# A decoder block on eight cores: the last group of heads gets its own division of work between VectorE, GpSimd and TensorE

## The chip, the cores and the metric

The kernel runs on one Trainium2 chip, on all 8 of its cores. Two cores share one of four sequences: both compute the whole attention and the two layers after it for their sequence, and each does the last layer for one half of the tokens. No core talks to another. The metric is the device time in microseconds (us) of the slowest core, from start to end of one execution; the span of a core, from its first to its last instruction, is a little shorter.

Each core has five engines with a queue each: TensorE (PE, matmuls, with weight loads shown as PEld), VectorE (DVE), ScalarE (ACT), GpSimd (POOL) and SyncE (SP, which starts the transfers). An engine runs its queue in order and waits at semaphores; GpSimd touches only the on-chip memory SBUF, while VectorE and ScalarE also read and write PSUM, the eight banks that matmuls write to.

## The reference

Three layers, each followed by a layer norm of the sum with its input. The first, in which the change lies, is a gated slot attention: per head (16 heads of 128 keys, 128 slots, 128 values, 256 tokens)

```
q, k, v = silu(short_conv(x @ W));  w = l2norm(silu(short_conv(x @ Ww)))
g = log_sigmoid(x @ Wf1 @ Wf2);  beta = sigmoid(x @ Wb)
for each token t:
    Sk = Sk * exp(g) + k (beta*w)^T          # 128 x 128
    Sv = Sv * exp(g) + (beta*w) v^T
    a  = softmax(q . Sk * 128**-0.5)         # over the 128 slots
    o  = a . Sv
o = rmsnorm(o) * norm_w * sigmoid(gate);  y = o @ Wo
```

The second layer picks one of four small networks per token by its token id, the third mixes two of six for the whole sequence.

## The kernel before

The 16 heads are worked in four groups of four (`body(h, ...)` on each engine, h = 0 to 3), 4 heads x 256 tokens = 1,024 columns, with slots or keys on the 128 partitions. The walk over the tokens is replaced by eight levels l = 1 to 8: blocks of 2^(l-1) tokens in the left half of a pair act on the right half, with products of decays (`lev`, level 1 in `pre` and `bw_t`) that are doubled from level to level. In a group there follow on each other:

- **Logits.** GpSimd doubles the decays (`update(l)`, L1521 and L1529, two instructions a level), ScalarE keeps the other half of them (`keep`, L1057), gathers left suffixes (`gather_q`, L1093, which waits for that level's update) and left keys (`gather_k`, L1008), TensorE multiplies keys and queries (`a_level`, L712), turns the suffixes (`t_level`, L730), ScalarE copies them out (`copy_rt`, L1085), VectorE masks the products (`mask`, L1273), TensorE forms the logits of the level (`s_level`, L749), VectorE scales them (`scale`, L1292) into `tm_t`, and GpSimd adds them to `s_t` (`add`, L1552) for levels 1 to 7; VectorE adds level 8 in halves (L1317).
- **Softmax.** TensorE transposes `s_t` (L774), VectorE takes row maxima (L1322), ScalarE does eight exponentials (L1122), TensorE transposes these back (L783), VectorE and ScalarE copy one half each to `a_t` (L1328 and L1125; semaphores `ats`).
- **Weights.** The probabilities are scaled with each level's decays, 512 columns a level: VectorE does places 1, 3 and 5 of the order `W_ORDER` (`scaled_probs`, L1300, two halves each), GpSimd the other five (L1571). TensorE forms the base product and eight level products (`near_tiles`, L797, and L824, L828 for levels 7 and 8) into the banks `WB`; VectorE puts them together in `ws_t` (L1340, L1348), ScalarE places them (L1140), with level 7 (L1143) and level 8 (L1146) apart.
- **Outputs.** TensorE multiplies weights and values (L843, L846); squares (ACT L1154), sums (DVE L1372), an argument (L1377), logarithm and exponential (ACT L1160, L1162), the normed outputs in two halves (DVE L1380); TensorE turns them (L866), VectorE gates them (L1391) to `og_t`.
- **Output product.** `og_t` times `Wo` (`wo_product`, L672), which VectorE adds to the residual (`wo_add`, L1258). In group h the product of group h-1 is done, right after the outputs.

In groups 0 to 2 each engine also does the projections and short convolutions of the next group between these steps (PE L566, DVE L1203). Group 3, the last, has none of that. Its own output product comes after it (`last_wo_product`, in the order of `HALF_ORDER`, second half first), then some matmuls whose results are unused (`keep_warm`), the first layer norm, the two other layers. The order on every engine is that in which the code is written; nothing reorders it.

Of the kernel before, what the change touches and what calls it, by code (L numbers as in the profile page):

```python
# [26 lines left out]
ALU = mybir.AluOpType  # L27
# [21 lines left out]
W_ORDER = (3, 2, 5, 4, 6, 1, 7, 8)  # L49
W_SMALL = 6  # L50
# [14 lines left out]
AP_VECTOR = (1, 3, 5)  # L65


def pool_products(h, k):
    return (8 - len(AP_VECTOR)) * h + sum(j not in AP_VECTOR for j in range(1, k + 1))


def vector_products(h, k):
    return len(AP_VECTOR) * h + sum(j in AP_VECTOR for j in range(1, k + 1))

HALF_ORDER = (1, 0)
VALUE_STEPS = (0, 2, 5, 7)
# [65 lines left out]
def build(nc, a):  # L142
# [203 lines left out]
    sas = sem("level_added")  # L346
    la = sem("last_level_added")
# [240 lines left out]
    def _(pe):  # L588
# [73 lines left out]
        def wo_product(h, bank):  # L662
            pe.wait_ge(d_wo[h % 2], 16 * (h // 2 + 1))
            pe.wait_ge(ogs, 2 * (h + 1))
            for i in range(TB):
                for s in range(NS):
                    mm = wo_matmul(h, bank[:, i * D:(i + 1) * D], i, s)
            mm.then_inc(wo_d, 1)
# [7 lines left out]
        def last_wo_product(banks):  # L676
            pe.wait_ge(d_wo[(G - 1) % 2], 16 * ((G - 1) // 2 + 1))
            for n, half in enumerate(HALF_ORDER):
                pe.wait_ge(ogs, 2 * (G - 1) + n + 1)
                for i in range(TB):  # L680
                    for s in range(half * HP, (half + 1) * HP):
                        mm = wo_matmul(G - 1, banks[i][:, 0:D], i, s, HALF_ORDER[0] * HP, (HALF_ORDER[1] + 1) * HP - 1)
# [3 lines left out]
        def body(h, par, n, last, ahead):  # L686
# [7 lines left out]
            def wo_pieces():  # L694
                if not last:
                    pe.wait_ge(cvt, 3 * HP * CONV_PIECES * (h + 2))
                wo_product(h - 1, TP[1] if last else J[1])
# [70 lines left out]
            piece(ORDER[LEVELS + 1])  # L768

            pe.wait_ge(rts, 7 * h + 7)  # L770
            for i in range(NBLK):
                if i % 4 == 0:
                    pe.wait_ge(la, 2 * h + i // 4 + 1)
                mm = nc.tensor.transpose(TP[i // 4][:, i % 4 * P:(i % 4 + 1) * P], s_t[:, i * P:(i + 1) * P], ident)  # L774
                if i % 4 == 3:
                    mm.then_inc(st_d, 1)
            piece(2 * T_V)

# [14 lines left out]
            def near_tiles(bank, stationary, moving, width):  # L793
                for i in range(NBLK):
# [11 lines left out]
            for k, l in enumerate(W_ORDER, 1):  # L806
                if k in AP_VECTOR:
# [3 lines left out]
                if k in (2, 3):  # L811
                    pe.wait_ge(mxs, 2 * h + 2)
                elif 4 <= k <= 7:
                    pe.wait_ge(wsl, 7 * h + k - 3)
                elif k == 8:
# [15 lines left out]
                if k == 5:  # L831
# [19 lines left out]
            if not is_first(h):  # L851
# [11 lines left out]
            for n, half in enumerate(HALF_ORDER):  # L863
# [137 lines left out]
    def _(act):  # L1001
# [43 lines left out]
        def body(h, par, n, last, ahead):  # L1045
# [66 lines left out]

            if not last:
# [28 lines left out]
            act.wait_ge(w_d, 9 * h + 8)  # L1142
            nc.scalar.activation(wd_t[0:P // 2, :].rearrange("p (i t) -> p i t", t=P)[:, :, P // 2:P],  # L1143
                                 WB[7][0:P // 2, :].rearrange("p (i t) -> p i t", t=P // 2), ACT.Copy).then_inc(w7s, 1)
            act.wait_ge(w_d, 9 * h + 9)
            nc.scalar.activation(wx_t[:, :], WB[8][:, :], ACT.Copy).then_inc(wxs, 1)  # L1146
# [12 lines left out]
            act.wait_ge(ras, h + 1)  # L1159
            nc.scalar.activation(rarg, rarg, ACT.Ln).then_inc(rls, 1)  # L1160
            act.wait_ge(rls, h + 1)
            nc.scalar.activation(rr, rarg, ACT.Exp, scale=-0.5).then_inc(rss, 1)  # L1162
# [46 lines left out]
    def _(dve):  # L1209
# [28 lines left out]
        def first_logits(h):  # L1238
            dve.wait_ge(qkb, h + 1)
            dve.wait_ge(bws, h + 1)  # L1240
            for half in HALF_ORDER:
                nc.vector.tensor_tensor(s_t[:, half * HC:(half + 1) * HC], SP_[half][:, :],
# [432 lines left out]
```

## Time and profile before

| | us |
|---|---|
| median of 3 runs | 299.77 (299.51 to 326.95) |
| the profiled execution | 299.56 |
| its slowest core, core 6, span | 297.8 |
| shortest and longest span of the 8 cores | 293.9, 297.8 |
| busy on core 6: PE, DVE, ACT, POOL | 272.0, 214.3, 198.8, 148.4 |
| group 3 on core 6: start of its levels, of the softmax's transposes, of the outputs, of its own output product | 209.7, 231.0, 248.4, 256.2 |

The profile's page shows engine times for the slowest core; a busy PE is not a PE at its peak, since matmuls are pipelined. The clock that TensorE was granted is told as a share of full speed: 1.00 is 2.4 GHz, 0.50 is 1.2 GHz. The stretch from about 210 us to 256 us is that of group 3; what comes before is three groups of another make-up, and what comes after is not touched by the change.

### The profile page before, as it was taken

How to read it: one execution, taken by the hardware profiler on the slowest of the kernel's cores; microseconds unless marked ns; L12 is line 12 of the kernel's file. 1: busy time of each engine (PE TensorE's matmuls, PEld its weight loads, DVE VectorE, ACT ScalarE, POOL GpSimd, SP SyncE). 2: the span in 40 equal slices, each digit the busy share in tenths (PEclk: the TensorE clock that was granted, in tenths of full speed). 3: DMA queues.
4: the chain of work that ended last, by engine and by line, in shares of the span. 5: the costliest groups of instructions: out<-in, count | busy, mean ns of one | idle time of the engine just before them, and what ended most of it. 6: DMA issues, size and time to landing. Idle time of an engine off the chain costs nothing. (4 is left out here: it accounts for less than half of the span.)

```text
span 297.8 us, 6747 instructions; the slowest of 8 cores (293.9 to 297.8 us)
## 1 busy us (share of the span) xinstructions
PE 272.0 (91%) x2620; PEld 229.2 (77%) x2620; DVE 214.3 (72%) x456; ACT 198.8 (67%) x352; POOL 148.4 (50%) x123
## 2 busy tenths in 40 slices
PE   6999799999899899999999999999977898999593
PEld 5687677898788578979877898888766697878492
DVE  1378588995789999858989997699935645635462
ACT  1178989858878986589988948889873616223160
POOL 0003079931693996309698841595998350000000
PEclk9999999999999999999999999999999799999979
DMA  6949462222202202311030000003920000000000
GB/s 157 311 131 244 139 241 74 70 73 70 73 4 72 72 3 71 99 48 71 0 144 0 2 3 0 2 2 109 334 103 0 2 2 2 0 0 1 0 3 18
DMA packets 6256, 20.49 MB, mean 69 GB/s; under 512 B 832, under 2 KB 1360, under 8 KB 5968
## 3 DMA queue, kind: packets, MB, share of 16 engines
q1 hardware_dynamic: 6224, 20.05, 21.9%
q8 instruction: 21, 0.34, 0.5%
q14 instruction: 11, 0.09, 0.1%
HBM read 19.90 MB, written 0.15 MB: 67 GB/s over the span
## 5 line engine op out<-in xcount | busy, mean ns | idle before, releaser
L1203 DVE SCALAR_TENSOR_TENSOR pre<-j,taps_t,pre 128x255 f32<-128x255 f32 (+2 forms) x192 | 77.4, 471 | 16.5 <-ACT pre L957 16.5
L566 PE MATMUL j<-x_t,wts 128*128 128x256 f32 x232 | 57.3, 392 | 5.5 <-DVE pre L1203 3.6
L566 PEld LDWEIGHTS j<-x_t,wts 128*128 128x128 f32 x232 | 43.7, 196 | 15.2 <-issue 10.0
L1552 POOL TENSOR_TENSOR s_t<-s_t,tm_t 128x512 f32<-128x512 f32 x28 | 36.0, 1287 | 21.6 <-DVE tm_t L1292 21.4
L957 ACT ACTIVATE pre<-j,taps_t 128x256 f32<-128x256 f32 x64 | 26.6, 470 | 14.5 <-PE j L566 14.5
L1571 POOL TENSOR_TENSOR ap_t<-a_t,lev 128x512 f32<-128x512 f32 x16 | 21.1, 1343 | 27.3 <-ACT a_t L1125 27.3
L749 PE MATMUL s<-am_t,rt_t 128*128 128x128 f32 x224 | 29.7, 276 | 0.8 <-issue 0.8
L1292 DVE TENSOR_TENSOR tm_t<-s,lev 128x512 f32<-128x512 f32 x28 | 19.3, 689 | 13.2 <-PE s L749 12.9
L749 PEld LDWEIGHTS s<-am_t,rt_t 128*128 128x128 f32 x224 | 27.4, 192 | 1.4 <-DVE am_t L1273 0.6
L1588 POOL TENSOR_TENSOR sm<-sm 128x2 f32<-128x2 f32 (+1 forms) x3 | 2.0, 656 | 50.6 <-DVE sm L1411 50.6
L1085 ACT ACTIVATE rt_t<-t 128x512 f32<-128x512 f32 x28 | 16.5, 590 | 15.0 <-PE t L730 15.0
L1529 POOL TENSOR_TENSOR lev<-lev 128x512 f32<-128x512 f32 x20 | 24.7, 1234 | 0.0
L1504 POOL TENSOR_TENSOR pre<-pre,beta_b 128x1024 f32<-128x1024 f32 x4 | 11.0, 2760 | 24.8 <-DMA beta_b<-beta_scratch 24.4
L1521 POOL TENSOR_TENSOR lev<-lev 128x512 f32<-128x512 f32 x20 | 22.8, 1139 | 0.0
L1057 ACT ACTIVATE lev<-lev 128x1024 f32<-128x1024 f32 x20 | 22.5, 1123 | 0.0
L1093 ACT ACTIVATE a_t<-lev 128x512 f32<-128x512 f32 x24 | 15.3, 638 | 6.1 <-POOL lev L1529 5.0
L712 PEld LDWEIGHTS m<-pre,ap_t 128*64 128x64 f32 x384 | 13.1, 137 | 7.3 <-issue 5.1
L730 PE MATMUL t<-cst,a_t 128*128 128x128 f32 x96 | 15.6, 285 | 2.8 <-ACT a_t L1093 1.5
L1008 ACT ACTIVATE ap_t<-pre 128x512 f32<-128x512 f32 x24 | 15.2, 632 | 2.6 <-PE m L712 2.6
L712 PE MATMUL m<-pre,ap_t 128*64 128x64 f32 x384 | 16.5, 228 | 0.0
L1273 DVE TENSOR_TENSOR am_t<-m,cst 128x512 f32<-128x512 f32 x24 | 16.3, 681 | 0.0
L962 ACT ACTIVATE pre<-pre 128x1024 f32<-128x1024 f32 x16 | 16.2, 1054 | 0.1
(207 smaller groups left out, 582.1 us busy)
## 6 DMA issues: line engine op xcount, KB each, us to landing
wts<-in_w_proj SPq DMA_DIRECT2D x16, 512.0 KB, 4.7
wts<-in_w_mix SPq DMA_DIRECT2D x1, 2259.0 KB, 10.5
wts<-in_w_low SPq DMA_DIRECT2D x8, 256.0 KB, 3.3
beta_b<-beta_scratch SPq DMA_DIRECT2D x4, 512.0 KB, 5.9
wo_t<-in_w_o SPq DMA_DIRECT2D x4, 512.0 KB, 8.1
pre<-in_w_ctx SPq DMA_DIRECT2D x1, 1024.0 KB, 8.2
cst<-in_consts SPq DMA_DIRECT2D x1, 608.0 KB, 10.7
lev<-in_w_setup SPq DMA_DIRECT2D x1, 272.0 KB, 7.6
```

The lines of the kernel that those rows point to most:

```text
L566: mm = nc.tensor.matmul(out, wts[:, o:o + P], x_t[:, c * T:(c + 1) * T], start=(c == 0), stop=(c == DC - 1))
L712: mm = nc.tensor.matmul(out[q * PT:(q + 1) * PT, b * PT:(b + 1) * PT], left_tile(kl_t, b, q, l), right_tile(queries, b, q, l), start=True, ...
L749: mm = nc.tensor.matmul(out[:, b * P:(b + 1) * P], buf(rt_t, l)[:, b * P:(b + 1) * P], buf(am_t, l)[:, b * P:(b + 1) * P], start=True, sto ...
L957: nc.scalar.activation(pt(par, which)[:, s * T:(s + 1) * T], J[i % 2][:, j * T:(j + 1) * T], ACT.Copy, scale=tap_col(h, s, which, TAPS - 1 ...
L1057: nc.scalar.activation(kept_pair(l, u), kept_pair(l - 1, u), ACT.Copy).then_inc(kpt, 1)
L1085: nc.scalar.activation(buf(rt_t, l), TP[l % 2][:, :], ACT.Copy).then_inc(rts, 1)
L1203: nc.vector.scalar_tensor_tensor(y[:, n:T], J[i % 2][:, j * T:(j + 1) * T - n], tap_col(h, s, which, TAPS - 1 - n), y[:, n:T], ALU.mult, A ...
L1292: nc.vector.tensor_tensor(compact(buf(tm_t, l), l), compact(SP_[l % 2][:, :], l), decay, ALU.mult).then_inc(sms, 1)
L1521: nc.gpsimd.tensor_tensor(halves(p_of(par, l), u)[:, :, 1, :], hp[:, :, 1, :], hp[:, :, 0, u - 1:u].to_broadcast([P, N // (2 * u), u]), AL ...
L1529: nc.gpsimd.tensor_tensor(halves(q_of(par, l), u)[:, :, 0, :], halves(qv, u)[:, :, 0, :], hp[:, :, 1, u - 1:u].to_broadcast([P, N // (2 * ...
L1552: nc.gpsimd.tensor_tensor(dst, dst, src, ALU.add).then_inc(sas, 1)
L1571: nc.gpsimd.tensor_tensor(compact(ap_t[:, k % APS * HALF:(k % APS + 1) * HALF], l), right(a_t[:, :], l), p_right(par, l), ALU.mult).then_i ...
```

## The change

In the last group alone:

- VectorE writes the diagonal logits to the PSUM banks `J` in place of `s_t`, and adds the levels 1 to 7 there itself, in halves of 128x256, between mask and scale; GpSimd adds nothing in this group. ScalarE copies the left tokens of level 8 from `J` to `s_t` (two halves), VectorE adds level 8 into the right ones.
- The output product of group 2 moves from behind the outputs into the softmax: one half of it ahead of the transposes of the logits, one half behind them, in bank `SP_[1]`; VectorE adds it ahead of its copy to `a_t`.
- Level products come in the order 3, 2, 5, 7, 8, 4, 6, 1 (before 3, 2, 5, 4, 6, 1, 7, 8); VectorE also scales place 7, so that each of VectorE and GpSimd has four. Values are turned behind place 3. VectorE, not ScalarE, places level 7; ScalarE copies level 8 ahead of its placing.
- The norm's argument, logarithm, exponential and normed outputs are done by halves, first half first, and so are the turns and the last output product.

In all groups VectorE sums the numerators by halves, the first ahead of the copy to `a_t`, scales the first halves of its three places ahead of the second ones, and in groups 0 to 2 does the last taps ahead of the product of queries and keys. In group 2 the residual's add (of group 1's product) goes ahead of the normed outputs. No transfer is added, taken away or moved.

VectorE from the mask of level 6 to the end of group 3's logits, before (am_t is a masked product, tm_t a scaled level, s_t the logits in SBUF):

```order
L1273 TENSOR_TENSOR am_t<-m,cst 128x512
L1292 TENSOR_TENSOR tm_t<-s,lev 128x512
L1273 TENSOR_TENSOR am_t<-m,cst 128x512
L1292 TENSOR_TENSOR tm_t<-s,lev 128x512
L1279 COPY am_t<-m 128x512
L1292 TENSOR_TENSOR tm_t<-s,lev 128x512 x2
L1317 TENSOR_TENSOR s_t<-s_t,tm_t 128x2x128 x2
```

and now (j is the pair of PSUM banks):

```order
L1317 TENSOR_TENSOR am_t<-m,cst 128x512
L1348 TENSOR_TENSOR j<-j,tm_t 128x32x8 x2
L1336 TENSOR_TENSOR tm_t<-s,lev 128x512
L1317 TENSOR_TENSOR am_t<-m,cst 128x512
L1348 TENSOR_TENSOR j<-j,tm_t 128x16x16 x2
L1336 TENSOR_TENSOR tm_t<-s,lev 128x512
L1323 COPY am_t<-m 128x512
L1348 TENSOR_TENSOR j<-j,tm_t 128x8x32 x2
L1336 TENSOR_TENSOR tm_t<-s,lev 128x512
L1348 TENSOR_TENSOR j<-j,tm_t 128x4x64 x2
L1336 TENSOR_TENSOR tm_t<-s,lev 128x512
L1381 TENSOR_TENSOR s_t<-j,tm_t 128x2x128 x2
```

Between a mask and the next scale there now stand the two halves of an add, and one add stands between the last two scales.

TensorE in group 3 from the last two levels' logits to the last level product, before (s, t, m, j are PSUM banks, the base product has a_t):

```order
L749 MATMUL s<-am_t,rt_t 128x128 x8
L774 MATMUL t<-cst,s_t 128x128 x8
L783 MATMUL m<-cst,am_t 128x128 x8
L592 MATMUL s<-cst 128x128 x2
L797 MATMUL s<-a_t,bw_t 64x64 x16
L797 MATMUL s<-ap_t,lev 64x32 x16
L797 MATMUL t<-ap_t,lev 64x32 x32
L797 MATMUL s<-ap_t,lev 64x32 x32
L646 MATMUL m<-cst,pre 128x128 x8
L797 MATMUL t<-ap_t,bw_t 64x32 x16
L824 MATMUL t<-ap_t,lev 64x64 x8
L828 MATMUL s<-ap_t,lev 128x128 x4
```

and now:

```order
L767 MATMUL s<-am_t,rt_t 128x128 x8
L690 MATMUL s<-wo_t,og_t 128x256 x4
L797 MATMUL t<-cst,s_t 128x128 x8
L690 MATMUL s<-wo_t,og_t 128x256 x4
L808 MATMUL m<-cst,am_t 128x128 x8
L609 MATMUL s<-cst 128x128 x2
L822 MATMUL s<-a_t,bw_t 64x64 x16
L822 MATMUL s<-ap_t,lev 64x32 x16
L822 MATMUL t<-ap_t,lev 64x32 x32
L663 MATMUL m<-cst,pre 128x128 x8
L854 MATMUL s<-ap_t,lev 64x64 x8
L858 MATMUL s<-ap_t,lev 128x128 x4
```

The two halves of the output product of group 2 stand around the transposes of the logits, and levels 7 and 8 (64x64 and 128x128) have moved ahead.

TensorE from the end of the outputs to the matmuls behind the last output product, before:

```order
L846 MATMUL m<-vc_t,wx_t 128x128
L672 MATMUL t<-wo_t,og_t 128x256 x8
L866 MATMUL s<-cst,am_t 128x128 x8
L672 MATMUL j<-wo_t,og_t 128x256 x8
L592 MATMUL t<-cst 128x128 x12
```

and now:

```order
L873 MATMUL m<-vc_t,wd_t 128x128 x2
L876 MATMUL m<-vc_t,wx_t 128x128
L896 MATMUL s<-cst,am_t 128x128 x8
L690 MATMUL j<-wo_t,og_t 128x256 x8
L609 MATMUL t<-cst 128x128 x12
```

The turns now follow the outputs with nothing between.

The diff, cut to its core:

```diff
+W_ORDER_LAST = (3, 2, 5, 7, 8, 4, 6, 1)
+AP_VECTOR_LAST = (1, 3, 5, 7)
+def turn_order(h):
+    return (0, 1) if h == G - 1 else HALF_ORDER
...
@@ TensorE, body
             piece(ORDER[LEVELS + 1])
+            if last:
+                pe.wait_ge(sms, 8 * h + 7)
+                wo_product(h - 1, SP_[1], [0])
...
             piece(2 * T_V)
+            if last:
+                wo_product(h - 1, SP_[1], [1])
...
-            pe.wait_ge(ats[0], h + 1)
-            pe.wait_ge(ats[1], h + 1)
-            near_tiles(WB[0], bw_t, a_t, TS).then_inc(w_d, 1)
+            for half in range(2):
+                pe.wait_ge(ats[half], h + 1)
+                mm = near_tiles(WB[0], bw_t, a_t, TS, range(half * NBLK // 2, (half + 1) * NBLK // 2))
+            mm.then_inc(w_d, 1)
...
-                if k == 5:
+                if k == (3 if last else 5):
                     values(h, par)
...
-            if not is_first(h):
+            if not is_first(h) and not last:
                 wo_pieces()
@@ ScalarE, body
+            if last:
+                act.wait_ge(sas, 7 * h + LEVELS - 1)
+                for half in range(2):
+                    nc.scalar.activation(left(s_t[:, half * HC:(half + 1) * HC], LEVELS), left(J[half][:, :], LEVELS),
+                                         ACT.Copy).then_inc(lcs, 1)
...
+            if last:
+                act.wait_ge(w_d, 9 * h + 6)
+                nc.scalar.activation(wx_t[:, :], WB[5][:, :], ACT.Copy).then_inc(wxs, 1)
             act.wait_ge(wsl, 7 * h + 7)
...
-            act.wait_ge(ras, h + 1)
-            nc.scalar.activation(rarg, rarg, ACT.Ln).then_inc(rls, 1)
+            for n in range(2 if last else 1):
+                cols = slice(4 * n, 4 * n + 4) if last else slice(0, NBLK)
+                act.wait_ge(ras, h + n + 1)
+                nc.scalar.activation(rarg[:, cols], rarg[:, cols], ACT.Ln).then_inc(rls, 1)
...
@@ VectorE, body
+            def add(l):
+                dve.wait_ge(sms, 8 * h + l)
...
+                for half in range(2):
+                    dst = right(J[half][:, :], l)
+                    o = l % 2 * HALF + half * HALF // 2
+                    ins = nc.vector.tensor_tensor(dst, dst, compact(tm_t[:, o:o + HALF // 2], l), ALU.add)
+                ins.then_inc(sas, 1)
...
+                if last and l > 1:
+                    add(l - 1)
                 scale(l)
...
+            numerators(0)
+            if last:
+                wo_add(h - 1, SP_[1])
             dve.wait_ge(at_d, 2 * h + 1)
             nc.vector.tensor_copy(a_t[:, 0:HC], MP[0][:, :]).then_inc(ats[0], 1)
-            scaled_probs(AP_VECTOR[0], 0)
+            for k in AP_VECTOR:
+                scaled_probs(k, 0)
             dve.wait_ge(ats[1], h + 1)
...
+                if last and k == 3:
+                    next_weights(h, 5)
+                    nc.vector.tensor_copy(wd_t[0:P // 2, :].rearrange("p (i t) -> p i t", t=P)[:, :, P // 2:P],
+                                          WB[4][0:P // 2, :].rearrange("p (i t) -> p i t", t=P // 2)).then_inc(w7s, 1)
...
+            square_sums(0)
+            if last:
+                norm_argument(slice(0, 4), 1)
+                square_sums(1)
+                norm_argument(slice(4, 8), 2)
+                for half in range(2):
+                    dve.wait_ge(rss, h + half + 1)
+                    norm_outputs(half)
...
@@ GpSimd, body
             for l in range(4, LEVELS + 1):
                 update(l)
-                add(l - 3)
-            for l in range(LEVELS - 2, LEVELS):
-                add(l)
+                if not last:
+                    add(l - 3)
+            if not last:
+                for l in range(LEVELS - 2, LEVELS):
+                    add(l)
```

## Rows read from the trace of the kernel before

**Rows 1.** View of the cores: span and mean granted clock of a core.

```profile
core 1: 297.3 us, clock 0.993
core 6: 297.8 us, clock 0.987
```

**Rows 2.** Timeline of core 6, group 3's levels, ScalarE: start, duration, instruction [idle before <-releaser].

```profile
213.76 0.63 ACT L1093 ACTIVATE a_t<-lev 128x512 f32<-128x512 f32 x1
...
215.30 1.05 ACT L1057 ACTIVATE lev<-lev 128x1024 f32<-128x1024 f32 x1
...
217.06 0.63 ACT L1093 ACTIVATE a_t<-lev 128x512 f32<-128x512 f32 x1 [0.71 <-POOL lev L1529]
...
223.74 0.63 ACT L1093 ACTIVATE a_t<-lev 128x512 f32<-128x512 f32 x1 [0.72 <-POOL lev L1529]
```

**Rows 3.** Timeline of core 6, the end of group 3's logits.

```profile
227.25 2.03 PE L749 MATMUL s<-am_t,rt_t 128*128 128x128 f32 x16
...
229.32 0.69 DVE L1292 TENSOR_TENSOR tm_t<-s,lev 128x512 f32<-128x512 f32 x1 [0.28 <-PE s L749]
230.41 0.76 DVE L1317 TENSOR_TENSOR s_t<-s_t,tm_t 128x256 f32<-128x256 f32 x2 [0.41 <-POOL s_t L1552]
...
230.99 1.06 PE L774 MATMUL t<-cst,s_t 128*128 128x128 f32 x8 [1.71 <-DVE s_t L1317]
```

**Rows 4.** Groups of VectorE by line and shape: count, busy us, mean ns.

```profile
L1300 DVE TENSOR_TENSOR ap_t<-m,lev 128x256 f32<-128x256 f32 x24 | 8.6, 415 | 2.1 <-ACT a_t L1125 2.1
L1348 DVE COPY_PREDICATED ws_t<-msk,t 128x256 f32<-128x256 uint8 x12 | 7.7, 643 | 6.0 <-PE t L797 6.0
```

**Rows 5.** Timeline of core 6, group 3's softmax: both copies to a_t.

```profile
234.14 0.69 DVE L1328 COPY a_t<-m 128x512 f32<-128x512 f32 x1 [0.80 <-PE m L783]
...
235.18 0.60 ACT L1125 ACTIVATE a_t<-m 128x512 f32<-128x512 f32 x1 [0.42 <-PE m L783]
```

**Rows 6.** Timeline of core 6, TensorE: base product, then places 2 and 3.

```profile
235.92 1.98 PE L797 MATMUL s<-a_t,bw_t 128*64 128x64 f32 x32
...
238.97 2.05 PE L797 MATMUL t<-ap_t,lev 128*64 128x32 f32 x64
```

**Rows 7.** Timeline of core 1, TensorE: base product, then the start of place 2.

```profile
236.59 1.15 PE L797 MATMUL s<-a_t,bw_t 128*64 128x64 f32 x32 [0.33 <-ACT a_t L1125]
...
238.44 0.75 PE L797 MATMUL t<-ap_t,lev 128*64 128x32 f32 x19
```

**Rows 8.** Timeline of core 6, from the last level products to the outputs.

```profile
245.08 0.73 DVE L1348 COPY_PREDICATED ws_t<-msk,t 128x256 f32<-128x256 uint8 x1 [1.64 <-PE t L797]
...
245.85 1.28 ACT L1140 ACTIVATE wd_t<-ws_t 64x512 f32<-64x512 f32 x2 [0.81 <-DVE ws_t L1348]
245.85 1.16 PE L828 MATMUL s<-ap_t,lev 128*128 128x128 f32 x8
...
248.37 0.68 PE L843 MATMUL m<-vc_t,wd_t 128*128 128x128 f32 x4 [1.36 <-ACT wx_t L1146]
```

**Rows 9.** Timeline of core 6, from the outputs to the turns.

```profile
251.12 3.62 PE L672 MATMUL t<-wo_t,og_t 128*128 128x256 f32 x16
251.32 0.60 ACT L1154 ACTIVATE a_t<-m 128x512 f32<-128x512 f32 x1 [0.74 <-PE m L846]
...
252.67 0.17 DVE L1377 SCALAR_TENSOR_TENSOR sm<-sm 128x8 f32<-128x8 f32 x1
...
253.36 1.29 DVE L1380 TENSOR_TENSOR am_t<-m,sm 128x512 f32<-128x512 f32 x2 [0.52 <-ACT sm L1162]
254.58 1.04 PE L866 MATMUL s<-cst,am_t 128*128 128x128 f32 x8
```

**Rows 10.** Stretches of core 6: length, busy PE, PEld, DVE, ACT, POOL, clock, DMA.

```profile
229.00:235.00 6.00, 3.25 (x20) 2.10 (x19) 3.97 (x10) 2.17 (x8) 1.27 (x1) 1.00 0.00 0
234.00:240.00 6.00, 5.97 (x109) 5.31 (x109) 3.90 (x9) 3.69 (x6) 4.08 (x3) 0.72 0.01 3
247.00:250.00 3.00, 1.64 (x15) 1.66 (x15) 1.15 (x2) 2.50 (x5) 0.00 (x0) 1.00 0.00 0
```

More of the change, by code:

```diff
@@ L346, in build @@
     sas = sem("level_added")
+    lcs = sem("left_logits_copied")
     la = sem("last_level_added")
@@ L677, in last_wo_product @@
             pe.wait_ge(d_wo[(G - 1) % 2], 16 * ((G - 1) // 2 + 1))
-            for n, half in enumerate(HALF_ORDER):
+            order = turn_order(G - 1)
+            for n, half in enumerate(order):
                 pe.wait_ge(ogs, 2 * (G - 1) + n + 1)
@@ L694, in wo_pieces @@
             def wo_pieces():
-                if not last:
-                    pe.wait_ge(cvt, 3 * HP * CONV_PIECES * (h + 2))
-                wo_product(h - 1, TP[1] if last else J[1])
+                pe.wait_ge(cvt, 3 * HP * CONV_PIECES * (h + 2))
+                wo_product(h - 1, J[1])
             def a_level(l):
@@ L810, in body @@
                     pe.wait_ge(aps, pool_products(h, k))
-                if k in (2, 3):
+                if k == 1 and last:
+                    pe.wait_ge(wo_a, G - 1)
+                elif k in (2, 3):
                     pe.wait_ge(mxs, 2 * h + 2)
@@ L814, in body @@
                     pe.wait_ge(wsl, 7 * h + k - 3)
+                elif k == 8 and last:
+                    pe.wait_ge(wxs, G)
                 elif k == 8:
@@ L860, in body @@
                 pe_piece(pe, h + 2, 0)
-            for n, half in enumerate(HALF_ORDER):
+            for n, half in enumerate(turn_order(h)):
                 pe.wait_ge(ons, 2 * h + n + 1)
@@ L1368, in body, with square_sums @@
                 bw_product(h + 1, nxt)
-            for half in range(2):
+            def square_sums(half):
                 dve.wait_ge(osq, 2 * h + half + 1)
@@ L1383, in body @@
                                         ALU.mult).then_inc(ons, 1)
+            square_sums(0)
+            if last:
+                norm_argument(slice(0, 4), 1)
[4 more added lines that the diff above has]
+                    norm_outputs(half)
+            else:
+                square_sums(1)
+                norm_argument(slice(0, NBLK), 2)
+                if h == G - 2:
+                    wo_add(h - 1, J[1])
+                dve.wait_ge(rss, h + 1)
+                for half in HALF_ORDER:
+                    norm_outputs(half)
             if not last:
                 first_logits(h + 1)
-            if last:
-                dve.wait_ge(wo_d, h)
-            for n, half in enumerate(HALF_ORDER):
+            for n, half in enumerate(turn_order(h)):
                 dve.wait_ge(ont, 2 * h + n + 1)
@@ L1394, in body @@
                                                ALU.mult, ALU.mult).then_inc(ogs, 1)
-            if not is_first(h):
-                wo_add(h - 1, TP[1] if last else J[1])
+            if not is_first(h) and h < G - 2:
+                wo_add(h - 1, J[1])
         heads(dve, body)
```

100 lines of the change are left out of this document (63 added, 37 removed).

## The prediction, made before the changed kernel ran

> **What bounds the kernel now.** I read the view of the cores first: core 6 ends last with a span of 297.8 us, but core 1, at a higher mean clock, is only 0.5 behind it, so a change that helps one core helps the time only as far as the others follow [rows 1]. The profiled execution took 299.56 us, 1.8 more than its slowest span; the median shown is 299.77, 0.2 above it. All sums here stand against 299.56. Then I read the timeline of group 3, since the edits lie there.
>
> Its logits run at GpSimd's pace. ScalarE gathers a level's suffixes at 213.76, the next at 217.06, the last at 223.74, each time after some 0.7 us of waiting for GpSimd's update [rows 2]: three steps of 3.33 us. At the end it is GpSimd's add again that releases VectorE's last add, 0.4 us after the last scale was ready, and through it TensorE's transposes [rows 3]. In the weights TensorE is dense; from the last level product to the outputs a chain of ScalarE copies ends last [rows 8]. From the outputs to the turns, norm and output product end together: the normed outputs start at 253.36, but the turns wait until TensorE has done the product of group 2, about 254.6 [rows 9].
>
> TensorE's clock is the other bound. On core 6 it stood at 1.00 through 229 to 235 us, in which TensorE worked 3.25 of 6 us, with a pause of 1.7 us (229.28 to 230.99, [rows 3]) and short waits, and then fell to the lower level, 1.2 GHz: 0.72 is the mean of the next 6 us, which makes 0.28 x 6 = 1.7 us of lost full-speed time [rows 10]. Base product and place 1 therefore took 3.05 us, on core 1 at the higher level 1.85 [rows 6, 7].
>
> **The change, part by part.**
>
> *GpSimd's seven adds go.* Without them a step of the levels is ScalarE's own work: from 213.76 to the end of its keep, 216.35, is 2.59 us with all four instructions of a step [rows 2]. Three steps save 3 x (3.33 - 2.6) = 2.2 us. VectorE takes the adds: 14 halves of 128x256 that read and write PSUM. No row shows VectorE writing PSUM. The nearest is the same shape reading PSUM and writing SBUF, 0.415 us; the dearest 256-column row near it is a masked copy of 0.73, 0.64 in the mean [rows 4, 8]. I take 0.42, since operation and reading are the same, so 0.83 a level; with mask and scale (0.69 each [rows 3]) VectorE has 2.2 us per level against ScalarE's 2.6, and only the add of level 7 lies on the path, between the last two scales: the scale that began at 229.32 would begin some 0.5 later, less the 0.4 that the last add no longer waits for. That costs 0.1. ScalarE's copies of the left tokens lie beside the last scale. The first half of the output product (half of 3.62 [rows 9], 1.8 us) starts where the last logits end, 229.28, and ends at 231.1, 0.1 behind the old start of the transposes. Together **-2.0**.
>
> *Softmax.* The second half of the product pushes the first transposes back by 0.8 us; it ends at 232.05 + 1.8 = 233.9. VectorE's numerators and residual add, each taken at 0.69 as the copy of that size, stand ahead of that copy: the numerators hide under the product, the add ends at about 234.8, the copy at 235.5 in place of 234.83. ScalarE's copy still ends at 235.78 [rows 5], and the base product waited for that. Cost 0. VectorE now does three first halves before a second one, so place 1 is ready some four halves, 4 x 0.42 = 1.7 us, behind the copy, at 237.2; the base product, begun at 235.92, would be through at about 236.9 [rows 7]: **+0.25** (0 to 0.5).
>
> *Clock in the base product.* The pauses in the softmax are filled, so that the base product and place 1 run as on core 1: **-1.2** on core 6, 0 on core 1 [rows 6, 7].
>
> *Order of the level products.* The work is the same. But before, the last product ended at 247.0 and the outputs began at 248.37, 1.36 us later [rows 8]. Now the last one is level 1, behind which stand VectorE's masked copy and both placings: from 245.08 to 247.13 that pair took 2.05 us, with 0.12 ahead and 0.13 behind it 2.3 us [rows 8]. **+0.95**. Level 7's and 8's copies lie ahead, under TensorE's last three products.
>
> *Norm by halves, product gone.* The second square ends at 251.92 [rows 9]. ScalarE can then do logarithm and exponential of the first half (they work on four columns; VectorE's small instruction takes 0.17 [rows 9], so some 0.25 each with the hand-over, to 252.45), VectorE sums and forms the second argument until 252.85 and starts the normed outputs there, 0.5 earlier. The first turn can start 0.7 later, 253.55 in place of 254.58. **-1.0** (0.5 if only the norm counted), and it carries through, as the last output product is TensorE's own dense work.
>
> *Groups 0 to 2.* The first numerators fall into VectorE's wait for the transposes. The taps ahead of the products change what GpSimd and VectorE do beside each other; TensorE's pieces and output product stand ahead of the turns and hide it. In group 2 the residual add stands ahead of the normed outputs, at most 0.7 us of work (the copy of the same size, [rows 5]), of which I expect 0.3 to show and ScalarE's queue in the first levels to swallow it. 0 together; if a cover is gone, 0.3.
>
> *Without the clock* core 6 comes to 297.8 - 2.0 + 0.25 - 1.2 + 0.95 - 1.0 = 294.8, core 1 to 297.3 - 1.8 = 295.5. The time would be 295.5 + 1.8 = **297.3**.
>
> *New pauses.* TensorE now has nothing for 2.3 us ahead of the outputs, and nothing for about 2.2 us behind them (251.3, where the second square starts [rows 9], to 253.55), then two short turns with waits. Both pauses are longer than the 1.7 us ahead of the fall at 235 us [rows 3, 10]; a single pause of 1.36 us did not bring one [rows 8, 10]. So I expect falls here. A fall costs at most 1.7 us (above), at least nothing; in the base product it cost 1.2. I take 1.3. That one comes in one pause or in both differs from core to core, and the slowest counts: among eight cores one with both is likely. **+2.6**, 297.3 + 2.6 = 299.9.
>
> The Trainium skill, TensorE: Matmul & The Clock Gate, table "Why this matters for your kernels", names long pauses between bursts of matmuls as what brings the clock down in the middle of a kernel. If 2.3 us are not long in that sense, neither pause brings a fall and the time is 297.3; the trace speaks against it, since the clock fell behind a pause of 1.7 us.
>
> **Forecast and rivals.** About 2%, 6 us, is what a measurement of this kernel can tell from no change; every case but the remotest lies within that.
>
> - *Both pauses bring a fall on the slowest core* (forecast): **299.9**, chance 0.38; its own range is 299.0 to 300.8.
> - *One does*: 298.6, chance 0.25. For it: core 1 went through the same softmax without a fall [rows 7], so cores differ.
> - *Neither*: 297.3, chance 0.13.
> - *The logits don't get faster*: GpSimd was waited for, but ScalarE's keep, the masks or TensorE would then set the same pace. 299.9 + 2.0 = 301.9, chance 0.10. For it: ScalarE's step is within 0.8 us of the old one; against it: 0.7 us of wait for GpSimd at each gather [rows 2].
> - *Slower: VectorE becomes the bound of the levels.* If an add in PSUM costs 0.73 us a half, as that masked copy [rows 8], a level is 2 x 0.69 + 1.46 = 2.84 us. Seven adds cost 7 x 0.63 = 4.4 more, of which the 0.4 us per level that VectorE has to spare takes up 2.8; 1.6 is left: 299.9 + 1.6 = 301.5, chance 0.08. It decides from a pair of adds above 1.2 us. Against it: one operand of the cheap row comes from PSUM too.
> - Something else: 0.06.
>
> **The numbers.** The range 297.4 to 301.9 leaves out half of the case without falls, half of the last two named cases and most of the rest, about 0.2. Faster by over 2% (below 293.8) would need more than everything here without any fall: 0.02. Slower by over 2%: 0.03. Within: 0.95.
>
> **What would show it.** Gathers of suffixes 2.6 us apart in group 3, without waits for GpSimd; adds into PSUM of 0.42 us in the mean; base product and place 1 in about 1.9 us on every core; 2.3 us from the last level product to the outputs, 2.2 from the outputs to the turns; a clock of 0.5 in the outputs, or in the turns and the last output product, of most cores. I am wrong if the clock stays at 1.00 there (then the time is 297.3), if the transposes of the logits do not start about 2 us earlier against the start of group 3, or if VectorE's adds show 0.6 us or more.

## The result, and the profile after

The changed kernel takes **298.44 us** in the median of nine runs, the kernel before 299.77. The ratio of the two is **0.994, with a 95% interval of 0.991 to 0.997**: faster by 1.3 us in the medians and by 1.8 in the ratio, less than 2% and more than the scatter. In four of the eighteen runs, of 318 to 327 us, some cores stood at a lower mean clock; they are in the medians and left out of the ratio. The forecast was 299.9, with a range of 297.4 to 301.9. The time lay in the range, but the change gains where no gain was forecast.

The view of the cores of the changed kernel, span and mean granted clock, two of eight:

```profile
core 5: 297.2 us, clock 0.971
core 6: 290.9 us, clock 0.981
```

The profiled execution took 299.0 us, its slowest core 297.2. The spans of the eight cores differ by 6.3 us, 3.9 in the kernel before. Some 4 us of that is start-up: the first level product comes between 36.5 and 40.4 us, in the kernel before between 36.7 and 40.6. So the traces are compared here by stretches between two events on one core, in the mean of the eight cores. An event is the start of a step's first instruction on TensorE; of the last level product it is the start of its last instruction, so the stretch behind it is some 0.25 us longer than the pause:

```
stretch (us)                                       before   after   change
group 0: transposes of the logits to base product    6.07    5.66    -0.41
         base product to outputs                    12.26   11.64    -0.62
         outputs to turns                            8.36    7.85    -0.51
group 0's turns to the levels, levels of group 1    29.54   29.19    -0.35
group 1: transposes to turns                        27.28   27.17    -0.11
group 2: transposes to turns                        25.45   25.14    -0.31
group 3: levels, up to the transposes               21.25   19.26    -1.99
         transposes to last level product           15.25   14.91    -0.34
         last level product to outputs               1.64    2.48    +0.84
         outputs to turns                            6.21    6.64    +0.43
         turns to the end                           43.87   45.75    +1.88
```

Groups 0 to 2 give **-2.3 us** (with 0.04 ahead of group 3's levels against it), group 3 and what follows **+0.8**. The forecast had 0 for the first and +0.3 for the second.

**Group 3.** Its levels on core 5, ScalarE (timeline: start, duration, engine, line, instruction, out<-in with shapes, count, [idle before <-releaser]):

```profile
210.59 0.63 ACT L1123 ACTIVATE a_t<-lev 128x512 f32<-128x512 f32 x1
213.26 0.63 ACT L1123 ACTIVATE a_t<-lev 128x512 f32<-128x512 f32 x1
```

The gathers stand 2.67 us apart without a wait, where GpSimd was waited for in [rows 2]. The groups of VectorE by line and shape give the price of the new additions (L1348, read from PSUM and written to it) beside that of the scaled probabilities (L1358, read from PSUM, written to SBUF):

```profile
L1358 DVE TENSOR_TENSOR ap_t<-m,lev 128x256 f32<-128x256 f32 x26 | 9.0, 412 | 0.6 <-PE s L822 0.6
L1348 DVE TENSOR_TENSOR j<-j,tm_t 128x256 f32<-128x256 f32 x14 | 5.3, 423 | 0.0
```

Now the end of the weights on core 5, up to the last output product (timeline, several engines):

```profile
239.90 1.10 PE L822 MATMUL s<-ap_t,bw_t 128*64 128x32 f32 x32
...
241.12 0.72 DVE L1424 COPY_PREDICATED ws_t<-msk,s 128x256 f32<-128x256 uint8 x1 [0.48 <-PE s L822]
...
241.88 1.28 ACT L1178 ACTIVATE wd_t<-ws_t 64x512 f32<-64x512 f32 x2 [3.16 <-DVE ws_t L1424]
...
243.26 1.19 PE L873 MATMUL m<-vc_t,wd_t 128*128 128x128 f32 x4 [2.26 <-issue]
...
250.93 1.25 PE L896 MATMUL s<-cst,am_t 128*128 128x128 f32 x8 [2.21 <-DVE am_t L1462]
...
252.52 5.38 PE L690 MATMUL j<-wo_t,og_t 128*128 128x256 f32 x16 [0.34 <-DVE og_t L1488]
```

Against [rows 8, 9] the masked copy and both placings of level 1 stand between last product and outputs, a pause of 2.26 us. The product of group 2 no longer stands behind the outputs, and a second pause of 2.21 us is there. The stretches of core 5 (length, then busy us of PE, PEld, DVE, ACT, POOL, the granted clock, DMA), and two of core 6 behind them:

```profile
229.00:235.00 6.00, 5.72 (x140) 5.00 (x139) 5.37 (x14) 3.59 (x6) 4.19 (x4) 1.00 0.01 3
243.00:249.00 6.00, 5.46 (x24) 5.19 (x24) 1.49 (x4) 2.28 (x4) 0.00 (x0) 0.50 0.01 3
252.50:257.90 5.40, 5.38 (x18) 4.48 (x19) 1.25 (x3) 0.00 (x0) 0.00 (x0) 0.68 0.00 0
```

```profile
240.00:243.00 3.00, 2.88 (x24) 2.75 (x24) 1.14 (x3) 1.91 (x3) 0.00 (x0) 1.00 0.02 5
245.00:251.50 6.50, 6.25 (x24) 5.07 (x25) 2.83 (x6) 1.35 (x2) 0.00 (x0) 0.74 0.00 0
```

The softmax and base product keep 1.00, where core 6 fell to 0.72 before [rows 10]. The outputs run at 0.50, the lower level, and the last output product at 0.68. Seven of the eight cores show the clock down in both places, core 6 only in the second.

**Groups 0 to 2.** TensorE in group 0 on core 6 of the kernel before:

```profile
76.96 1.15 PE L797 MATMUL s<-a_t,bw_t 128*64 128x64 f32 x32 [0.34 <-ACT a_t L1125]
...
82.08 1.64 PE L797 MATMUL s<-ap_t,lev 128*64 128x32 f32 x49 [0.76 <-issue]
...
95.52 1.89 PE L566 MATMUL j<-x_t,wts 128*128 128x256 f32 x8
97.60 1.25 PE L866 MATMUL t<-cst,am_t 128*128 128x128 f32 x8 [0.19 <-DVE am_t L1380]
```

and on core 5 of the changed one:

```profile
75.28 1.15 PE L822 MATMUL s<-a_t,bw_t 128*64 128x64 f32 x32
...
79.15 2.04 PE L822 MATMUL s<-ap_t,lev 128*64 128x32 f32 x64
...
92.99 1.89 PE L583 MATMUL j<-x_t,wts 128*128 128x256 f32 x8
94.72 1.04 PE L896 MATMUL t<-cst,am_t 128*128 128x128 f32 x8
```

Three idle stretches of TensorE are gone on this core: 0.34 us ahead of the base product (it waited for ScalarE's copy of the second half of a_t, and now begins with the first half), 0.76 in place 4 (15 of the 64 instructions of places 4 and 5 stand ahead of it), and the wait for VectorE ahead of the turns.

### The profile page after: what moved, and what is told of

The parts are those of the page before. It is cut to its first block, busy times and chain, and to the rows that moved or that the text cites. A ratio compares the mean times of both kernels' runs of the same rounds, so it can differ in the third digit from the quotient of the medians.

```text
span 297.2 us, 6766 instructions; the slowest of 8 cores (290.9 to 297.2 us)
## 1 busy us (share of the span) xinstructions
PE 274.5 (92%) x2620; PEld 232.7 (78%) x2620; DVE 220.9 (74%) x478; ACT 199.4 (67%) x355; POOL 138.9 (47%) x115
## 4 chain that ended last, share of the span: by engine, by line
PE 63%; DVE 11%; issue 8%; ACT 1%; POOL 0%; POOLq 0%; DVEq 0%
PE j L583 9%; PE s L767 8%; PE s L822 5%; PE t L822 4%; PE t L748 4%; PE j L690 4%; PE m L730 4%; PE j L587 4%; PE m L873 2%; DVE pre L1244 2%; PE m L930 2%; PE s L636 2%; PE j L598 2%; PE m L663 1%; PE j L921 1%
## 5 line engine op out<-in xcount | busy, mean ns | idle before, releaser
L583 PEld LDWEIGHTS j<-x_t,wts 128*128 128x128 f32 x232 | 43.3, 195 | 14.9 <-issue 9.9
L1649 POOL TENSOR_TENSOR s_t<-s_t,tm_t 128x512 f32<-128x512 f32 x21 | 26.9, 1280 | 21.2 <-DVE tm_t L1336 21.1
L1670 POOL TENSOR_TENSOR ap_t<-a_t,lev 128x512 f32<-128x512 f32 x15 | 19.8, 1348 | 32.8 <-ACT a_t L1160 32.8
L1601 POOL TENSOR_TENSOR pre<-pre,beta_b 128x1024 f32<-128x1024 f32 x4 | 9.5, 2364 | 24.0 <-DMA beta_b<-beta_scratch 23.6
```

The lines of the kernel that those rows point to most:

```text
L583: mm = nc.tensor.matmul(out, wts[:, o:o + P], x_t[:, c * T:(c + 1) * T], start=(c == 0), stop=(c == DC - 1))
L1649: nc.gpsimd.tensor_tensor(dst, dst, src, ALU.add).then_inc(sas, 1)
L1670: nc.gpsimd.tensor_tensor(compact(ap_t[:, k % APS * HALF:(k % APS + 1) * HALF], l), right(a_t[:, :], l), p_right(par, l), ALU.mult).then_i ...
```

## The experiments

Ratios are against the kernel before, run on the same chip beside each; one hundredth is 3.0 us. Stretches are means of the eight cores.

**1 and 2: which groups?** Each half of the change alone. In the first, the edits of groups 0 to 2 are taken back:

```diff
-            for half in range(2):
+            if not last:
+                pe.wait_ge(ats[0], h + 1)
+                pe.wait_ge(ats[1], h + 1)
+                mm = near_tiles(WB[0], bw_t, a_t, TS)
+            else:
+                for half in range(2):
...
-            numerators(0)
             if last:
+                numerators(0)
                 wo_add(h - 1, SP_[1])
...
-            for k in AP_VECTOR:
+            both = AP_VECTOR if last else AP_VECTOR[:1]
+            for k in both:
                 scaled_probs(k, 0)
...
-                dve_taps(dve, h + 1, nxt, 2 * T_V + 1)
                 qk_product(h + 1, nxt)
+                dve_taps(dve, h + 1, nxt, 2 * T_V + 1)
```

> The changed kernel with groups 0 to 2 as before (base product behind both copies of a_t, one sum of the numerators, places in the old order, taps behind the product of queries and keys); group 3 keeps all its edits, with the residual add of group 2 that they need. Theory A (the 2.3 us between the two traces in groups 0 to 2 are what the change gains, and group 3 returns what the logits win): 298.4 + 2.3 = 300.7, so 0.5 to 1.5 us slower than before. Rival B (those 2.3 us are start-up and scatter between executions, and the gain is group 3's): 298.4, as the changed kernel.

The second is the kernel before with exactly these edits put into groups 0 to 2.

> The kernel before with the edits of groups 0 to 2 alone; group 3 untouched. Theory A: 299.8 - 2.3 = 297.5, better than the changed kernel; the logits of group 0 start base product 0.4 earlier, the stall of 0.8 us ahead of place 5 in group 0 is gone, and the outputs of group 0 start 1.0 us after the transposes earlier. Rival B: 299.8.

Measured: group 3 alone 1.0018 (0.9986 to 1.0049), which is +0.5 us with an interval of -0.4 to +1.5. Its runs scatter more than the others': the median of all twelve is 301.27, and eleven of them lie between 297.8 and 302.9. In the profiled one, of 302.9, the clock also fell in group 0 of core 0, where base product to last level product took 13.95 us; why is not known. From group 2's turns to the end that trace stands 1.1 us above the kernel before. Groups 0 to 2 alone take **0.9916 (0.9891 to 0.9941), -2.5 us**, median 296.9. The product of the two is 0.9934, the whole change had 0.994. In the second the stretches are those of the changed kernel: transposes to base product 5.66, 5.71 and 5.68 in the three groups, outputs to turns 7.85 in group 0. Theory A holds, rival B falls.

**7, 8 and 10: which edit of groups 0 to 2?** Each alone in the kernel before. The base product by halves:

```diff
-            pe.wait_ge(ats[0], h + 1)
-            pe.wait_ge(ats[1], h + 1)
-            near_tiles(WB[0], bw_t, a_t, TS).then_inc(w_d, 1)
+            if last:
...
+            else:
+                for half in range(2):
+                    pe.wait_ge(ats[half], h + 1)
+                    mm = near_tiles(WB[0], bw_t, a_t, TS, range(half * NBLK // 2, (half + 1) * NBLK // 2))
+            mm.then_inc(w_d, 1)
```

> The kernel before with the base product of groups 0 to 2 begun behind the first copy of a_t, and nothing else. If the base product is what brings the gain: transposes to base product 5.7 in place of 6.1 in each group, 3 x 0.4 = 1.2 us less in all, near 298.2. If VectorE's order (places by halves, taps ahead of the products) is needed for it to reach the turns: group 0's outputs to turns grow by what the base product wins, 299.0.

The taps ahead:

```diff
-                qk_product(h + 1, nxt)
                 dve_taps(dve, h + 1, nxt, 2 * T_V + 1)
+                qk_product(h + 1, nxt)
```

> The kernel before with VectorE's last taps ahead of the product of queries and keys in groups 0 to 2, and nothing else. If this order freed group 0's path from outputs to turns (8.36 in the mean before, 7.85 in the changed kernel) and the 0.2 us behind it: 0.7 us less, 298.7. If the places by halves did that: 299.4.

The places and numerators by halves (the first numerators ahead of the copy to a_t, three first halves ahead of the second ones):

```diff
+            if not last:
+                dve.wait_ge(exs, 8 * h + 4)
+                nc.vector.tensor_reduce(zs[:, 0:4], a_n[:, 0:HC].rearrange("p (i m) -> p i m", m=P),
+                                        AX.X, ALU.add).then_inc(zrs, 1)
...
-            scaled_probs(AP_VECTOR[0], 0)
+            both = AP_VECTOR[:1] if last else AP_VECTOR
+            for k in both:
+                scaled_probs(k, 0)
```

> The kernel before with, in groups 0 to 2, VectorE's sum of the first numerators early and its three places written first halves first; base product behind both copies, taps behind the product as before. Theory (base product and taps are what freed the path, 1.2 and 0.7 us and more where group 0's weights no longer stall): no change, 299.4, transposes to base product 6.1, outputs to turns of group 0 8.4. Rival (the earlier second numerators let VectorE reach the product with the write gates earlier): group 0's outputs to turns below 8.0, 298.8.

Measured: the base product by halves **0.9951 (0.9929 to 0.9973), -1.5 us**; the taps 0.9990 (0.9970 to 1.0011), -0.3, not told apart from nothing; the places 1.0023 (0.9988 to 1.0058), not told apart from nothing either. The 1.0 us between the base product alone and the three edits together is not assigned to one of the other two. On TensorE of core 4 with the base product by halves alone, it starts at once, places 4 and 5 have no gap, and the turns come right behind the piece:

```profile
76.09 1.15 PE L797 MATMUL s<-a_t,bw_t 128*64 128x64 f32 x32
...
79.97 2.04 PE L797 MATMUL s<-ap_t,lev 128*64 128x32 f32 x64
...
95.53 1.19 PE L872 MATMUL t<-cst,am_t 128*128 128x128 f32 x8
```

Six of eight cores look so; on the other two the gap stays, and there outputs to turns take 8.7.

Why 0.4 us in the base product moves group 0's turns by 1.6 on those six cores is to be read on VectorE and GpSimd. In the kernel before, core 6, these are VectorE's product of queries and keys and a product of the same size on GpSimd, first in group 0, then in group 1:

```profile
85.87 2.36 POOL L1504 TENSOR_TENSOR pre<-pre,beta_b 128x1024 f32<-128x1024 f32 x1
86.46 2.85 DVE L1225 TENSOR_TENSOR tm_t<-pre 128x1024 f32<-128x1024 f32 x1
...
141.80 1.32 DVE L1225 TENSOR_TENSOR tm_t<-pre 128x1024 f32<-128x1024 f32 x1
142.19 3.16 POOL L1504 TENSOR_TENSOR pre<-pre,beta_b 128x1024 f32<-128x1024 f32 x1
```

The one that begins second is the long one. In group 0 of the kernel before GpSimd begins first on all eight cores, 14.9 to 15.0 us behind the transposes; VectorE's product begins at 15.0 to 15.8 and ends at 18.4 whenever it began, and the turns come at 26.7 on every core. With the base product by halves VectorE's product begins at 14.3 on the six cores, ahead of GpSimd's, and takes 1.6 us; the turns come at 25.1. On the other two it begins at 15.02, 0.07 behind GpSimd's, takes 3.37, and the turns come at 26.7 as before. In the changed kernel the taps come first and the product is begun at 16.6 or later; it still ends at 18.4, but with the taps done by then.

With the taps ahead outputs to turns take 7.85 on every core and the levels of group 1 0.14 less, but the base product still starts at 6.07. With the places by halves group 0's outputs to turns take 7.90 in the mean, which is that experiment's rival and not its theory; the time doesn't show it.

**9: the logits.** The additions back on GpSimd, in SBUF:

```diff
-                if not last:
-                    add(l - 3)
-            if not last:
-                for l in range(LEVELS - 2, LEVELS):
-                    add(l)
+                add(l - 3)
+            for l in range(LEVELS - 2, LEVELS):
+                add(l)
...
-                if last and l > 1:
-                    add(l - 1)
```

> The changed kernel with the level logits of group 3 added on GpSimd in SBUF again (no adds in PSUM, no copies of the left tokens); the rest as changed. Theory: GpSimd sets the pace again, levels of group 3 to the transposes 21.3 us in place of 19.3, 298.4 + 2.0 = 300.4. Rival (the product of group 2 that now stands ahead of the transposes, or ScalarE, sets the end of the logits anyway): 298.4 to 299.

Measured: 1.0015 (0.9980 to 1.0050), median 300.15, 0.75 hundredths above the changed kernel, 2.2 us. Levels to transposes take 21.21 against 19.26. ScalarE's gathers stand 3.3 us apart again and wait:

```profile
217.02 0.63 ACT L1121 ACTIVATE a_t<-lev 128x512 f32<-128x512 f32 x1 [0.81 <-POOL lev L1612]
220.31 0.63 ACT L1121 ACTIVATE a_t<-lev 128x512 f32<-128x512 f32 x1 [0.72 <-POOL lev L1612]
```

**3 and 5: the pauses.** Products of the identity that nobody reads, in both pauses; 17 in each, then 8:

```diff
+            if last:
+                keep_warm(17, out=J[0])
             pe.wait_ge(vcs, 2 * h + 2)
...
+            if last:
+                keep_warm(17, out=J[0])
             for n, half in enumerate(turn_order(h)):
```

> The changed kernel with 17 products of the identity that nobody reads ahead of the outputs of group 3, and 17 ahead of its turns, each run of them at 0.12 us apiece some 2.0 us in a pause of 2.2 to 2.3 us. Theory C (each fall costs about 1.3 us on the cores that set the end): the granted clock stays at 1.00 from the weights to the turns, outputs to turns take 5.1 us in place of 6.7, and the time falls by 2.6 us to 295.8. Rival D (the falls are shared with ScalarE's and VectorE's chain and cost little): 298.4, with the clock at 1.00. Rival E (the fall comes all the same a little later): 298.4, with the lower clock in the last output product.

> The changed kernel with 8 unread products of the identity in each of the two pauses of group 3 (a product is two matrix instructions of 0.12 us in the trace, so 17 of them took 4.0 us and pushed outputs and turns back by 1.6 and 1.4 us; 8 take 1.9 and fit). Theory C (the falls cost what the pauses' fillers win): last level product to outputs 2.5, outputs to turns 5.1, no fall from the weights to the last output product, and 298.3 - 1.6 - 1.4 = 295.4. Rival D (the falls cost the end nothing): 298.4. Rival F (fillers this short leave pauses of 0.4 us and the clock falls all the same): lower clock in outputs or output product, 297 to 298.4.

Measured: 17 give 0.9970 (0.9950 to 0.9990), median 298.31, no fall from the weights to the last output product on any core, and no gain: the expectation had the filler's price wrong by two, and it pushed outputs and turns back by what the clock gave. Eight give **0.9876 (0.9851 to 0.9902), median 295.44**. TensorE of core 7, and one of its stretches:

```profile
241.65 2.05 PE L609 MATMUL j<-cst 128*128 128x128 f32 x16
243.98 0.68 PE L875 MATMUL m<-vc_t,wd_t 128*128 128x128 f32 x4 [0.28 <-issue]
...
246.73 1.95 PE L609 MATMUL j<-cst 128*128 128x128 f32 x16
249.10 1.25 PE L900 MATMUL s<-cst,am_t 128*128 128x128 f32 x8 [0.42 <-DVE am_t L1466]
250.69 3.69 PE L690 MATMUL j<-wo_t,og_t 128*128 128x256 f32 x16 [0.34 <-DVE og_t L1492]
```

```profile
243.00:249.00 6.00, 5.40 (x47) 5.05 (x45) 3.58 (x10) 4.21 (x10) 0.00 (x0) 1.00 0.01 3
```

Last level product to outputs is 2.49, outputs to turns 5.12. Theory C holds; D and F fall.

**11 and 12: one pause at a time,** with 17 products in one place and none in the other.

> The changed kernel with 17 unread products of the identity ahead of the outputs of group 3 alone (4.0 us, so the outputs start 1.6 us later than need be), none ahead of the turns. Theory: no fall in the outputs, outputs to turns 5.1 in place of 6.7; the pause of 2.2 us behind the outputs brings a fall on the slowest cores as it did with the old order (rest of the program 44.5 in place of 42.9): 295.4 + 1.6 + 1.3 = 298.3. Rival (only the first pause brings falls, the second one was the same fall's return): 297.0.

> The changed kernel with 17 unread products of the identity ahead of the turns of group 3 alone (4.0 us, so the turns start about 1.4 us later than need be at full clock), none ahead of the outputs. Theory: the fall in the outputs stays on most cores, outputs to turns 8 us or more where the filler too runs at the lower clock, none in the last output product: 295.4 + 1.4 + 1.5 = 298.3, more where the fall covers the filler. Rival (the first pause's fall goes too): 296.8.

Measured: 0.9940 (0.9918 to 0.9962), median 298.31, and 0.9941 (0.9919 to 0.9964), 297.7. Each pause brings a fall by itself: with the first one filled, seven of eight cores show the lower clock in turns or last output product; with the second one filled, all eight show it in the outputs, and outputs to turns take 8.1 us. Core 2 with the first filled, then core 0 with the second:

```profile
250.31 1.25 PE L898 MATMUL s<-cst,am_t 128*128 128x128 f32 x8 [2.21 <-DVE am_t L1464]
251.90 5.37 PE L690 MATMUL j<-wo_t,og_t 128*128 128x256 f32 x16 [0.34 <-DVE og_t L1490]
```

```profile
246.92 1.06 PE L873 MATMUL m<-vc_t,wd_t 128*128 128x128 f32 x4
...
248.20 4.38 PE L609 MATMUL j<-cst 128*128 128x128 f32 x34
...
253.96 3.69 PE L690 MATMUL j<-wo_t,og_t 128*128 128x256 f32 x16 [0.50 <-DVE og_t L1490]
```

The same 16 instructions take 5.37 us behind an unfilled pause and 3.69 behind a filled one. Neither experiment's rival holds.

**4 and 6: the order of the level products.** The old order in group 3, its copies where they were; then the same with 8 products in the second pause:

```diff
-W_ORDER_LAST = (3, 2, 5, 7, 8, 4, 6, 1)
+W_ORDER_LAST = W_ORDER
...
-            if not last:
-                act.wait_ge(w_d, 9 * h + 8)
+            act.wait_ge(w_d, 9 * h + 8)
...
-                if last and k == 3:
-                    next_weights(h, 5)
-                    nc.vector.tensor_copy(wd_t[0:P // 2, :].rearrange("p (i t) -> p i t", t=P)[:, :, P // 2:P],
```

> The changed kernel with the old order of the level products in group 3 (levels 7 and 8 last, their copies on ScalarE behind the placings), values still behind the third. Theory: from the last level product to the outputs 1.4 us in place of 2.3, and no fall in the outputs behind so short a pause, so 0.9 + 1.3 = 2.2 us faster than the changed kernel, 296.2. Rival: the fall comes all the same, then 0.9 faster, 297.5. Rival: VectorE's place 7 or the levels' copies end later in the old order and take back the 0.9: 298.4.

> The kernel with the old order of level products in group 3 and 8 unread products of the identity between its outputs and its turns. With the old order no core shows a fall in the outputs, but five of eight show one from 244.2 to 247.5 us, in the turns and the last output product, and on them the rest of the program takes 43.6 to 44.7 in place of 42.9. Theory: the pause of 2.2 us behind the outputs brings that fall, so with the filler no core has it, and the slowest cores gain about 1.5: 293.5 to 294.2. Rival: the fall on the slowest cores is caught up behind it (the later fall at 272 us is the same on all): 295.0.

Measured: **0.9841 (0.9810 to 0.9872), median 295.0**, and **0.9827 (0.9798 to 0.9857), 294.5**; 296.2 was expected of the first, and 293.5 to 294.2 of the second. Core 5 with the old order alone:

```profile
240.45 0.68 PE L871 MATMUL m<-vc_t,wd_t 128*128 128x128 f32 x4 [1.36 <-ACT wx_t L1179]
...
245.58 1.25 PE L894 MATMUL s<-cst,am_t 128*128 128x128 f32 x8 [2.21 <-DVE am_t L1452]
247.17 5.31 PE L690 MATMUL j<-wo_t,og_t 128*128 128x256 f32 x16 [0.34 <-DVE og_t L1478]
```

```profile
241.00:244.00 3.00, 2.37 (x22) 2.18 (x20) 0.85 (x2) 1.80 (x3) 0.00 (x0) 1.00 0.02 5
248.00:253.00 5.00, 5.00 (x22) 4.23 (x22) 1.21 (x4) 0.00 (x0) 0.00 (x0) 0.75 0.00 0
```

The pause ahead of the outputs is 1.36 us, and no core shows a fall in them: outputs to turns 5.12 on all eight. Last level product to outputs is 1.64, base product to last level product 10.03 against 10.20. The second pause of 2.21 us is still there, and five cores show the fall behind it; filled, none does, and turns to the end take 44.4 us in place of 45.4. The two times don't differ beyond their intervals, so the time doesn't decide between the second one's theory and its rival. Both beat the changed kernel by some 3 us and the kernel before by some 5.

## Why the prediction was wrong, point by point

- **The step that failed: "Groups 0 to 2 ... 0 together; if a cover is gone, 0.3".** The edits there are worth -2.5 us by the second experiment. That step looked at VectorE's edits alone. It put the one on TensorE, the base product by halves, at nothing without a reason: the list of the change doesn't name it, but the loop in the diff runs in every group, and a first price was to be read, as in group 3 the base product waits 0.33 us for ScalarE's copy [rows 7]. It begins 0.41 earlier in each group, and that edit alone is worth -1.5 us. In groups 1 and 2 only 0.1 and 0.3 of the 0.41 reach the turns. The larger part is group 0's: 1.5 up to the turns, 1.2 with that edit alone, since VectorE's product then begins ahead of GpSimd's on six cores; that size stood in no single wait. The cover that was named was not there either: in group 0 TensorE's pieces take 7.85 us from outputs to turns, but before, the turns came after 8.36 in the mean, up to 8.73, since VectorE was the later one. Group 0's own rows would have said so; only group 3's were read.
- **Logits, -2.0: held.** Levels to transposes took 1.99 less, and with the additions back on GpSimd 1.95 of it returns. The addition was taken at 0.42 and measured 0.423; the rival that made VectorE the bound at 0.73 a half falls. The rival by which the logits don't get faster falls with it.
- **Softmax, place 1 and the clock in the base product: held together.** From the transposes to the last level product core 1 took 14.56 us before, at full clock, core 6 15.75; now it is 14.9 on every core, +0.35 and -0.84, where +0.25 and -0.95 were forecast. That base product and place 1 take 1.9 us on every core did not come: from 230.59 to 232.86 they take 2.27 on core 5, with a wait for VectorE's place 1 of 0.17 in it.
- **Order of the level products, +0.95: held,** 0.84 from the last product to the outputs; the old order takes that back, and 0.17 ahead of it.
- **Norm by halves and product gone, -1.0: held,** outputs to turns 6.21 before and 5.12 wherever the clock stays up.
- **Two falls, +2.6: held in place, and in size as near as the runs tell.** Both are there on seven cores. Filling both pauses takes 298.44 to 295.44, 3.0 by the medians and 1.9 by the ratios; 1.5 stand in outputs to turns (6.64 against 5.12) and 1.2 behind the turns (45.75 against 44.55). The bound "at most 1.7" for one fall was wrong: on core 5 the lower level lasted through all outputs, which took 5.5 us in place of 2.9, and outputs to turns 7.66 in place of 5.12, 2.5 us. The case without falls did not come: pauses of 2.2 and 2.3 us bring a fall on five to eight of eight cores, one of 1.4 us on none. The Trainium skill, TensorE: Matmul & The Clock Gate, table "Why this matters for your kernels", names long pauses between bursts of matmuls as what brings the clock down; these pauses are shorter than those it warns of and brought it down all the same, so the measurement decides.

Without groups 0 to 2 the forecast of 299.9 stands 0.3 above the profiled execution of before, and group 3 alone measured +0.5, -0.4 to +1.5. So the reading of group 3 was right in its signs and near in its sizes, and the sum failed on the term that was not worked out.

**What stays open:** what the gap in group 0's place 4 is, 0.3 to 1.0 us on seven of the eight cores of the kernel before. The profile gives no releaser for it. In every kernel and on every core that has one above 0.25 us, it stands ahead of the same instruction of TensorE, the 582nd matmul of the trace in group 0 and the 1,198th in group 1, so it goes with a place in the program; more is not shown. Base product to last level product takes 10.1 to 10.9 us on every core of the kernel before, 9.64 in group 2; with the base product by halves alone the gap is left on two cores of eight, and gaps turn up in group 1's weights instead (9.75 us before, 10.05 after).

## What to carry to other kernels

A diff of a loop body is costed for every iteration that runs it: each edit is looked for in each group, on each engine, and the idle time just ahead of the moved instruction in that group's own rows is its first price. It need not be the last: where two engines run beside each other, 0.4 us can decide which one begins first, and here group 0's turns came 1.6 us earlier for it. "Hidden behind TensorE" is a claim with a number, the length of the cover against the length of the chain, and both are to be read for the group in question. A chain that leaves TensorE idle for longer than before, here 2.3 us in place of 1.4, is paid twice, once in the wait and once in the clock of the work behind it, and unread products in the pause, short enough to end ahead of the real work, bring the second payment back.

## What the runs showed of the hardware

- A product of the 128x128 identity in float32 is two matrix instructions in the trace: 8 stand as x16 and take 2.0 us, 17 as x34 and take 4.06, so about 0.24 us for one.
- An addition that reads and writes PSUM costs VectorE 0.423 us for 128x256, against 0.412 for a product that reads PSUM and writes SBUF.
- A VectorE product of 128x1024 float32 from SBUF to SBUF took 1.2 to 1.6 us where it began ahead of GpSimd's product of that size, which then took 3.2 to 3.5. Where it began 0.06 to 0.9 us behind, it took 2.5 to 3.4 and ended 1.1 us after GpSimd's, which took 2.4 (kernel before and base product by halves, groups 0 to 2, all cores).
- Behind a pause of 1.36 us TensorE kept 2.4 GHz on eight of eight cores; behind those of 2.2 and 2.3 us it fell to 1.2 GHz on five to eight of eight. The same sixteen instructions of the last output product take 3.69 us at the one level and up to 5.4 where the fall lies in them.
